# A tanh recurrence written as two activations of ScalarE per step, with a fourth PSUM bank for the first products

## Chip, core and metric

One NeuronCore of a Trainium2 chip runs the whole kernel as one program. The metric is the device time of one execution in microseconds (us). Engines are named as in the profile: PE is TensorE's matmul, PEld its weight load, DVE VectorE, ACT ScalarE, POOL GpSimd, SP SyncE.

## What is computed

A small hybrid block on X of 8 sequences x 512 tokens x 128 features: attention, a mixture of experts (MoE), a recurrence over time, and the same MoE again, each added to the residual stream after a layer norm. The recurrence treats batch rows apart and has 32 states each; its 512 steps must follow one another:

```
x = x + attention(layernorm(x))      # xpos rotation, softmax, decay 0.9**|i-j|
x = x + ffn(layernorm(x))            # 64 routed experts (top 8), 2 shared
x = x + scan(layernorm(x))           # x has shape (8, 512, 128)
x = x + ffn(layernorm(x))

def scan(x):
    Bu = einsum('bsd,nd->bsn', x, B_w) + B_b          # n = 32 states
    Aexp = exp(A)
    state = 0
    for t in range(512):
        state = tanh(state * Aexp + Bu[:, t])
        states[:, t] = state
    return einsum('bsn,en->bse', states, C_w) + C_b + x @ D_w.T + D_b
```

## The kernel before

The program is written engine by engine, with semaphores set out by hand. It begins with the attention of the eight sequences (functions `attention` of each engine). Then come 16 jobs of MoE work: tokens are cut into 8 chunks of 64 time steps (x 8 sequences = 512 tokens, `NC` = 8, `TC` = 64), and a chunk passes through the MoE twice, so job (0, c) is the first pass of chunk c and job (1, c) the second. `JOBS` runs the first pass five chunks ahead of the second.

A job has 20 **slots** (`NH`), one for each 128 hidden units. All engines walk the same list of 320 slots in order. For slot s, in the functions called `main`:

- PE makes the first product of s (`first_product`, three 128x512 matmuls into one of `NHP` = 3 PSUM banks `hid_ps`), and the second product of slot s - 4 (`second_product`): three matmuls with split operands where the slot is in `SPLIT` (half of them), one f32 matmul otherwise.
- ACT applies Silu with bias to the bank (L567), and in `high_part` copies the rounded high part `hid_hi` of slot s - 2 (L576) where that slot is split.
- DVE multiplies slot s - 1 by its gates (L724). POOL or DVE takes the difference `hid_lo` (L492, L732).

Before PE fills a bank of `hid_ps` anew, it waits (`wait_hidden` in `first_product`) until slot s - 3 has been through Silu and, from the fifth slot of a job on, through the gate product.

The recurrence lies in between. One chunk's scan has 64 steps, spread over 29 slots (`STEPS_IN`, `SLOTS_IN`: 9 steps in 4 slots), so the eight scans fill slots 40 to 271 without a break. The function `slots` sets where the steps stand in a queue: the first step of a slot ahead of `main`, the second between `main` and `high_part`, a third behind that, then the other stages. Both step engines use the same places.

A step handles all 8 sequences at once: 4 sequences x 32 states on the 128 partitions, times g = 0, 1 for the two halves. `st[:, c, g, t]` is the state. Before the change one step is one instruction on each of two engines: DVE computes u = st * aexp + bu for both g (L742, 128x2), ACT waits for it and computes tanh(u) into `st` (L580, 128x2), and the next step's L742 waits for that. `bu` lies in PSUM bank 7, four chunks side by side, written by DVE from PE's product (L822). Since the queues run in order, whatever stands behind a waiting L580 on ACT, or behind a waiting L742 on DVE, waits too.

When a scan has ended, PE multiplies the states by C_w (L996, after a wait on `st_ready`) and DVE adds the result to the residual.

Of the kernel before, what the change touches and what calls it, by code (L numbers as in the profile page):

```python
# [8 lines left out]
ALU = mybir.AluOpType  # L9
ACT = mybir.ActivationFunctionType  # L10
AX_X = mybir.AxisListType.X

P = 128
NB, L, D = 8, 512, 128
NE, HE = 64, 32
TC = 64
NC = L // TC
G = NB // 2
# [5 lines left out]

NSB = LAG + 1
NPB = 4
NHP = 3


GC = 4  # L30
# [13 lines left out]
LOWEST = -3.0e38  # L44
# [101 lines left out]
def fills(bank, task, what, c):  # L146

    return FILLS[bank].index((slot(task, what, c), SIDE[bank].index((task, what)), c))
# [6 lines left out]
def program(nc, X, Wqk, Wv, ropes, Dtab, ident, W1, W2, B1, B2, SB2, RW, RB, Acol, BwT, Bb, Ck, CD, DwT,  # L155
            gates, out):
    ctx = ExitStack()
    with ctx:
        def sb(name, shape, dt=F32, within=ctx):
            return within.enter_context(nc.sbuf_tensor(name, shape, dt))  # L160

        def sem(name):
            return ctx.enter_context(nc.semaphore(name))
# [3 lines left out]
        scores_ps, pT_ps, heads_ps = ps[0:2], ps[2:4], ps[4]  # L167
        proj_ps, side_ps = [ps[5], ps[7]], ps[6]

        hid_ps, y_ps, side, bu = ps[0:3], ps[3:5], ps[5:7], ps[7]  # L170


        idn = sb("idn", [P, P])
# [14 lines left out]
        aexp = sb("aexp", [P, 1])  # L188
# [24 lines left out]
        res = sb("res", [P, NC, G, D])  # L213

        st = sb("st", [P, NC, 2, TC])
        u = sb("u", [P, 2])

        attn = ExitStack()
        wqk = sb("wqk", [P, 4, D], within=attn)
# [22 lines left out]
        spread = sb("spread", [P, NGB, GC, 512])  # L242
        lg = sb("lg", [P, 2, G, NE])
        top = sb("top", [P, G, 8])
        th = sb("th", [P, G, NE])
        den = sb("den", [P, G, NE])
        gsum = sb("gsum", [P, G])
        ginv = sb("ginv", [P, G])
        gate = sb("gate", [P, G, NE])
        hid = sb("hid", [P, NSB, 512])  # L250
        hid_hi = sb("hid_hi", [P, NPB, 512], F32R)
        hid_lo = sb("hid_lo", [P, NPB, 512], F32R)
# [46 lines left out]
        lo_pool = sem("lo_pool")  # L299
        used = sem("used")  # L300
        yT_ready = sem("yT_ready")
        u_ready = sem("u_ready")
        st_ready = sem("st_ready")
        st_zero = sem("st_zero")
        stored = sem("stored")
# [23 lines left out]
        def bu_of(c):  # L329

            return bu[:, (c % 4) * 2 * TC:(c % 4 + 1) * 2 * TC]
# [166 lines left out]
        def _(act):  # L498
# [50 lines left out]
                attention(b, True)  # L549
            attention(NB - 1, False)  # L550
            act.wait_ge(w_ffn, ALL_FFN)
            nc.scalar.activation(aexp[:], acol[:], ACT.Exp).then_inc(aexp_ready, 1)
            nc.scalar.copy(onesr[:], ones[:])
            nc.scalar.copy(b2h[:], b2[:])
# [21 lines left out]
                        nc.scalar.copy(hid_hi[:, n % NPB], hid[:, n % NSB]).then_inc(hi_ready, 1)  # L576

            def step(c, t):
                act.wait_ge(u_ready, c * TC + t + 1)
                nc.scalar.activation(st[:, c, :, t], u[:], ACT.Tanh).then_inc(st_ready, 1)  # L580

            def stages(s):
                for i, task in enumerate(("finish1", "finish2")):
# [33 lines left out]
        def _(dve):  # L617
# [114 lines left out]
                        nc.vector.tensor_tensor(hid_lo[:, n % NPB], hid[:, n % NSB], hid_hi[:, n % NPB].bitcast(F32),  # L732
                                                ALU.subtract).then_inc(lo_dve, 1)

            def step(c, t):
                if t == 0:
                    dve.wait_ge(emptied[1], fills(1, "scan_in", "bu", c) + 1)
                if c or t:
                    dve.wait_ge(st_ready, c * TC + t)
                before = st[:, c, :, t - 1] if t else st[:, (c - 1) % NC, :, TC - 1]  # L740
                drive = bu_of(c).rearrange("p (g t) -> p g t", g=2)[:, :, t]
                nc.vector.scalar_tensor_tensor(u[:], before, aexp[:], drive, ALU.mult, ALU.add).then_inc(u_ready, 1)  # L742

            def per_token(cols, n):
                return cols.broadcast_to([P, G, n])

            def stages(s):
# [8 lines left out]
                for i, task in enumerate(("prepare1", "prepare2")):  # L756
                    for c in due(s, task, "stats"):
                        if i == 0:
                            dve.wait_ge(emptied[1], fills(1, task, "heads_transpose", c) + 1)
                        else:  # L760
                            dve.wait_ge(emptied[1], fills(1, "scan_out", "direct", c) + 1)
                        ln_stats(NB + job(i, c), res[:, c])
                    for c in due(s, task, "aggregate"):
                        ln_aggregate(NB + job(i, c))
                    for k in (0, 2):
                        for c in due(s, task, f"apply{k}"):
                            ln_apply(NB + job(i, c), res[:, c], xn, (k, k + 1))
                    for c in due(s, task, "low"):
                        q = job(i, c)
                        dve.wait_ge(xh_ready, q + 1)  # L770
                        nc.vector.tensor_tensor(xl[q % 2][:], xT[:], xh[q % 2][:].bitcast(F32), ALU.subtract).then_inc(xl_ready, 1)
                    for c in due(s, task, "maxima"):
                        before_logits = fills(1, task, "logits", c)
                        dve.wait_ge(filled[1], before_logits + 1)
                        nc.vector.tensor_tensor(lg[:, 0], side[1][:, 0:G * NE].rearrange("p (k e) -> p k e", k=G),
                                                rb[:].rearrange("p (o e) -> p o e", o=1).broadcast_to([P, G, NE]),
                                                ALU.add).then_inc(emptied[1], 1)
                        dve.wait_ge(emptied[1], before_logits + 1)
                        for k in range(G):
                            last = nc.vector.max(top[:, k], lg[:, 0, k])  # L780
                        last.then_inc(route_step, 1)
                    for c in due(s, task, "replace"):
                        dve.wait_ge(route_step, job(i, c) * ROUTE + 1)
                        for k in range(G):
                            last = nc.vector.match_replace(lg[:, 1, k], top[:, k], lg[:, 0, k], LOWEST)
                        last.then_inc(route_step, 1)
                    for c in due(s, task, "below_max"):
                        dve.wait_ge(route_step, job(i, c) * ROUTE + 2)
                        nc.vector.tensor_tensor(lg[:, 0], lg[:, 0], per_token(top[:, :, 0:1], NE), ALU.subtract).then_inc(route_step, 1)
                    for c in due(s, task, "reciprocal"):  # L790
                        dve.wait_ge(gexp_ready, job(i, c) + 1)
                        nc.vector.tensor_scalar(den[:], th[:], -1.0, 1.0, ALU.mult, ALU.add).then_inc(route_step, 1)
                        dve.wait_ge(route_step, job(i, c) * ROUTE + 4)
                        nc.vector.reciprocal(den[:], den[:]).then_inc(route_step, 1)
                    for c in due(s, task, "choose"):
                        r = job(i, c) * ROUTE
                        dve.wait_ge(route_step, r + 5)
                        nc.vector.scalar_tensor_tensor(gate[:], th[:], 1.0, den[:], ALU.add, ALU.mult).then_inc(route_step, 1)
                        dve.wait_ge(route_step, r + 6)
                        nc.vector.scalar_tensor_tensor(gate[:], lg[:, 1], LOWEST, gate[:], ALU.is_le, ALU.mult).then_inc(route_step, 1)  # L800
                    for c in due(s, task, "scale"):
                        r = job(i, c) * ROUTE
                        dve.wait_ge(route_step, r + 7)
                        nc.vector.tensor_reduce(gsum[:], gate[:], AX_X, ALU.add).then_inc(route_step, 1)
                        dve.wait_ge(route_step, r + 8)
                        nc.vector.reciprocal(ginv[:], gsum[:]).then_inc(route_step, 1)
                        dve.wait_ge(route_step, r + 9)
                        nc.vector.tensor_tensor(gate[:], gate[:], per_token(ginv[:].rearrange("p (k o) -> p k o", o=1), NE), ALU.mult).then_inc(route_step, 1)
                for c in due(s, "scan_out", "add"):
                    dve.wait_ge(filled[1], fills(1, "scan_out", "direct", c) + 1)  # L810
                    nc.vector.tensor_tensor(resid(c), side[1][:], resid(c), ALU.add).then_inc(emptied[1], 1)
# [9 lines left out]
                    dve.wait_ge(filled[1], fills(1, "scan_in", "bu", c) + 1)  # L821
                    nc.vector.tensor_scalar(bu_of(c), side[1][:, 0:2 * TC], bb[:], None, ALU.add).then_inc(emptied[1], 1)  # L822

            slots(main, step, low_part, stages)

        @block.tensor
        def _(pe):
            def transpose4(dst, parts):
                for k in range(4):
                    last = nc.tensor.transpose(dst[:, k * P:(k + 1) * P], parts(k), idn[:])  # L830
                return last
# [127 lines left out]
            def stages(s):  # L959
# [22 lines left out]
                for i, task in enumerate(("prepare1", "prepare2")):  # L982
                    for c in due(s, task, "gateT"):
                        pe.wait_ge(route_step, (job(i, c) + 1) * ROUTE)
                        fill(0, task, "gateT", c)
                        transpose4(side[0][0:NE], lambda k: gate[:, k]).then_inc(filled[0], 1)
                for c in due(s, "scan_out", "direct"):
                    fill(1, "scan_out", "direct", c)
                    nc.tensor.matmul(side[1][:], onesr[:], cdhl[:].rearrange("r k d -> r (k d)"), start=True, stop=False)
# [1 line left out]
                        nc.tensor.matmul(side[1][:, k * P:(k + 1) * P], xTs[:, c % NXS, k * P:(k + 1) * P], dwT[:],  # L991
                                         start=False, stop=False)
                for c in due(s, "scan_out", "product"):
                    pe.wait_ge(st_ready, (c + 1) * TC)
                    for k in range(G):
                        last = nc.tensor.matmul(side[1][:, k * P:(k + 1) * P], st[:, c].rearrange("p g t -> p (g t)"),  # L996
                                                ck[:, k], start=False, stop=(k == G - 1))
                    last.then_inc(filled[1], 1)
# [70 lines left out]
```

## Time and profile before

| | before |
|---|---|
| device time, median of 3 runs | 755.62 us (751.85 to 756.3) |
| device time of the profiled execution | 755.88 us |
| its span (first to last instruction) | 754.1 us |
| PE busy / PEld busy | 691.9 us (92%) / 450.3 us |
| DVE busy | 554.7 us (74%), 1755 instructions |
| ACT busy | 459.0 us (61%), 1209 instructions |
| POOL busy | 254.0 us (34%) |
| granted TensorE clock, mean | 0.980 |
| Silu, L567 | 320 instructions |
| tanh of the step, L580 | 512 instructions, 203 ns each |
| u of the step, L742 | 512 instructions, 210 ns each |

Busy time is the time in which an engine has at least one instruction recorded. Two records that follow each other overlap a little, so the time from the start of one instruction to the start of the next, here called its **spacing**, is shorter than its duration. A granted clock of 1.00 is 2.4 GHz on TensorE, 0.50 is 1.2 GHz. The attention takes the span up to about 155 us, the 320 slots the rest. The first step of the recurrence is at 232.7 us, the last ends at 665.8 us; this stretch is called the scan window below.

### The profile page before, as it was taken

Reading aid. Unit: us, or ns where it says so; the run is one execution under the profiler, and the core shown is the slowest. Engines: PE = TensorE matmul, PEld = TensorE weight load, DVE = VectorE, ACT = ScalarE, POOL = GpSimd, SP = SyncE. Lnnn points to the kernel's source line nnn. Section 1 sums busy time; section 2 is a strip of 40 time slices with the busy share of each in tenths; the row PEclk is TensorE's granted clock in tenths of the full one; section 3 lists DMA queues with packets and bytes.
Section 4 is the critical chain, followed back from the end, with each engine's and each line's share of the span. In section 5 each row is a group of like instructions: output and inputs, shape, how many; then the busy total and the mean of one; then the engine's idle time right before and its main releaser. Section 6 shows DMA issues by size and latency. Waiting matters only on the chain.

```text
span 754.1 us, 10170 instructions
## 1 busy us (share of the span) xinstructions
PE 691.9 (92%) x2792; PEld 450.3 (60%) x2792; DVE 554.7 (74%) x1755; ACT 459.0 (61%) x1209; POOL 254.0 (34%) x226
## 2 busy tenths in 40 slices
PE   2899999468999999999999999999999899999996
PEld 1444554245676566656566656666667576677664
DVE  2587776456697878786878787978797868776652
ACT  0336545344667685866586757775868576856563
POOL 0234433013343333433232423342433333424332
PEclk9899999969999999999999999999999999999999
DMA  6600000019476465656547565655666475748490
GB/s 237 182 15 28 14 14 0 0 45 193 93 146 145 93 134 105 130 108 136 101 105 147 115 124 125 127 123 115 123 129 148 90 148 105 155 97 185 99 213 20
DMA packets 54875, 83.21 MB, mean 110 GB/s; under 512 B 6436, under 2 KB 19240, under 8 KB 54440
## 3 DMA queue, kind: packets, MB, share of 16 engines
q1 hardware_dynamic: 54536, 81.12, 50.5%
q10 hardware_dynamic: 288, 1.51, 0.5%
q8 instruction: 20, 0.33, 0.2%
q14 instruction: 31, 0.25, 0.1%
HBM read 78.41 MB, written 4.19 MB: 110 GB/s over the span
## 4 chain that ended last, share of the span: by engine, by line
PE 50%; DVE 20%; ACT 12%; issue 9%; POOL 4%; DMA 3%; SPq 0%; POOLq 0%; DVEq 0%; ACTq 0%
PE bank L933 9%; PE bank L944 5%; PE bank L946 5%; PE bank L945 5%; PE bank L830 4%; ACT bank L567 4%; PE bank L862 4%; DVE u L742 4%; ACT st L580 4%; DVE hid L724 3%; PE bank L930 3%; PE bank L845 3%; PE bank L924 3%; PE bank L925 2%; DVE hid_lo L732 2%
## 5 line engine op out<-in xcount | busy, mean ns | idle before, releaser
L492 POOL TENSOR_TENSOR hid_lo<-hid,hid_hi 128x512 fp32r<-128x512 f32 x112 | 143.8, 1284 | 338.0 <-ACT hid_hi L576 338.0
L567 ACT ACTIVATE bank<-bank,b 128x512 f32<-128x512 f32 x256 | 166.6, 651 | 62.0 <-PE bank L946 61.1
L724 DVE TENSOR_TENSOR hid<-bank,spread 128x512 f32<-128x512 f32 x256 | 174.5, 683 | 36.3 <-ACT bank L567 23.6
L944 PE MATMUL bank<-xh,w1l 128*128 128x512 f32 x320 | 178.8, 559 | 6.7 <-DVE hid L724 6.2
L580 ACT ACTIVATE st<-u 128x2 f32<-128x2 f32 x512 | 104.0, 203 | 111.5 <-DVE u L742 111.0
L933 PE MATMUL bank<-hid,w 128*128 128x512 f32 x320 | 163.1, 591 | 0.0
L742 DVE SCALAR_TENSOR_TENSOR u<-st,aexp,bank 128x2 f32<-128x2 f32 x512 | 107.4, 210 | 70.9 <-ACT st L580 70.5
L946 PE MATMUL bank<-xh,w1h 128*128 128x512 f32 x320 | 126.9, 396 | 0.0
L945 PE MATMUL bank<-xl,w1h 128*128 128x512 f32 x320 | 126.2, 394 | 0.0
L576 ACT CAST hid_hi<-hid 128x512 fp32r<-128x512 f32 x160 | 97.4, 609 | 0.1
L944 PEld LDWEIGHTS bank<-xh,w1l 128*128 128x128 f32 x320 | 60.8, 190 | 48.1 <-DVE hid L724 23.8
L945 PEld LDWEIGHTS bank<-xl,w1h 128*128 128x128 f32 x320 | 61.0, 191 | 30.0 <-issue 25.2
L930 PE MATMUL bank<-hid_lo,w2h 128*128 128x512 f32 x160 | 66.4, 415 | 12.6 <-POOL hid_lo L492 6.3
L946 PEld LDWEIGHTS bank<-xh,w1h 128*128 128x128 f32 x320 | 60.3, 189 | 14.3
L933 PEld LDWEIGHTS bank<-hid,w 128*128 128x128 f32 x320 | 60.2, 188 | 14.5 <-issue 0.5
L924 PE MATMUL bank<-hid_hi,w2l 128*128 128x512 f32 x160 | 66.2, 414 | 0.0
L925 PE MATMUL bank<-hid_hi,w2h 128*128 128x512 f32 x160 | 63.1, 394 | 0.0
L436 POOL TENSOR_TENSOR rstd<-veps,mhalf 128x4 f32<-128x4 f32 x32 | 32.4, 1012 | 88.5 <-DVE veps L629 87.4
L567 ACT ACTIVATE hid<-bank,b 128x512 f32<-128x512 f32 x64 | 43.3, 680 | 9.5 <-PE bank L946 9.0
L930 PEld LDWEIGHTS bank<-hid_lo,w2h 128*128 128x128 f32 x160 | 30.2, 188 | 31.7 <-POOL hid_lo L492 13.8
L732 DVE TENSOR_TENSOR hid_lo<-hid,hid_hi 128x512 fp32r<-128x512 f32 x48 | 41.9, 874 | 8.9 <-ACT hid_hi L576 8.9
L924 PEld LDWEIGHTS bank<-hid_hi,w2l 128*128 128x128 f32 x160 | 30.1, 188 | 13.3 <-issue 3.9
(102 smaller groups left out, 891.1 us busy)
## 6 DMA issues: line engine op xcount, KB each, us to landing
spread<-gates SPq DMA_DIRECT2D x256, 256.0 KB, 9.4
w<-W SPq DMA_DIRECT2D x2, 1280.0 KB, 8.6
xin<-X SPq DMA_DIRECT2D x8, 256.0 KB, 2.8
res<-X SPq DMA_DIRECT2D x16, 128.0 KB, 3.1
gates<-gateT SPq DMA_DIRECT2D x16, 128.0 KB, 2.2
gateT<-gates SPq DMA_DIRECT2D x16, 128.0 KB, 6.2
out<-res SPq DMA_DIRECT2D x16, 128.0 KB, 8.6
rope<-ropes ACTq DMA_DIRECT2D x1, 1024.0 KB, 5.2
```

The lines of the kernel that those rows point to most:

```text
L492: nc.gpsimd.tensor_tensor(hid_lo[:, n % NPB], hid[:, n % NSB], hid_hi[:, n % NPB].bitcast(F32), ALU.subtract).then_inc(lo_pool, 1)
L567: nc.scalar.activation(act_out, hid_ps[n % NHP][:], ACT.Silu, bias=b1[:, j:j + 1]).then_inc(silu_ready, 1)
L576: nc.scalar.copy(hid_hi[:, n % NPB], hid[:, n % NSB]).then_inc(hi_ready, 1)
L580: nc.scalar.activation(st[:, c, :, t], u[:], ACT.Tanh).then_inc(st_ready, 1)
L724: nc.vector.tensor_tensor(hid[:, n % NSB], hid_ps[n % NHP][:], spread[:, r // GC % NGB, r % GC], ALU.mult).then_inc(gated_ready, 1)
L742: nc.vector.scalar_tensor_tensor(u[:], before, aexp[:], drive, ALU.mult, ALU.add).then_inc(u_ready, 1)
L924: nc.tensor.matmul(y[:], w2l[:, cols], high, start=(j == 0), stop=False)
L930: nc.tensor.matmul(y[:], w2h[:, cols], low, start=False, stop=(j == NH - 1)).then_inc(used, 1)
L933: nc.tensor.matmul(y[:], w2[:, cols], hid[:, n % NSB], start=False, stop=(j == NH - 1)).then_inc(used, 1)
L944: nc.tensor.matmul(first[:], w1l[:, cols], xh[q % 2][:], start=True, stop=False)
L945: nc.tensor.matmul(first[:], w1h[:, cols], xl[q % 2][:], start=False, stop=False)
L946: nc.tensor.matmul(first[:], w1h[:, cols], xh[q % 2][:], start=False, stop=True).then_inc(hid_done, 1)
```

## The change

- `step` on DVE is gone, with L742, the tile `u` and its semaphore.
- `step` on ACT issues two activations (128x1) instead of one (128x2), one for each g: tanh(scale * in + bias) with the old state as input, `aexp` (one value per partition) as scale and the column of `bu` for this g and t as bias. The second operand that varies by partition is why g = 0 and g = 1 can't share an instruction. Each waits for the previous step of its own g on ACT's own semaphore. The first step of a chunk also waits until `bu` of the chunk has been written.
- `bu` moves from PSUM bank 7 into SBUF, and that bank becomes the fourth of `hid_ps` (`NHP` = 4).
- PE's wait ahead of L996 counts two increments per step.
- The tile `gate` is dropped and `th` is used in its place. ACT waits once for `consts_ready`.

```diff
-NHP = 3
+NHP = 4
...
-        hid_ps, y_ps, side, bu = ps[0:3], ps[3:5], ps[5:7], ps[7]
+        hid_ps, y_ps, side = ps[0:3] + ps[7:8], ps[3:5], ps[5:7]
...
-        u = sb("u", [P, 2])
+        bu = sb("bu", [P, 512])
...
             def step(c, t):
-                act.wait_ge(u_ready, c * TC + t + 1)
-                nc.scalar.activation(st[:, c, :, t], u[:], ACT.Tanh).then_inc(st_ready, 1)
+                if t == 0:
+                    act.wait_ge(aexp_ready, 1)
+                    act.wait_ge(emptied[1], fills(1, "scan_in", "bu", c) + 1)
+                n = c * TC + t
+                for g in range(2):
+                    if n > 0:
+                        act.wait_ge(st_ready, 2 * n - 1 + g)
+                    before = st[:, c, g, t - 1:t] if t else st[:, (c - 1) % NC, g, TC - 1:TC]
+                    nc.scalar.activation(st[:, c, g, t:t + 1], before, ACT.Tanh, bias=bu_of(c)[:, g * TC + t:g * TC + t + 1],
+                                         scale=aexp[:]).then_inc(st_ready, 1)
...
-            def step(c, t):
-                if t == 0:
-                    dve.wait_ge(emptied[1], fills(1, "scan_in", "bu", c) + 1)
-                if c or t:
-                    dve.wait_ge(st_ready, c * TC + t)
-                before = st[:, c, :, t - 1] if t else st[:, (c - 1) % NC, :, TC - 1]
-                drive = bu_of(c).rearrange("p (g t) -> p g t", g=2)[:, :, t]
-                nc.vector.scalar_tensor_tensor(u[:], before, aexp[:], drive, ALU.mult, ALU.add).then_inc(u_ready, 1)
...
-            slots(main, step, low_part, stages)
+            slots(main, None, low_part, stages)
...
-                    pe.wait_ge(st_ready, (c + 1) * TC)
+                    pe.wait_ge(st_ready, 2 * (c + 1) * TC)
```

The order of the instructions on ACT, some slots into the first scan, in the program before (`bank<-bank,b` is the Silu, `hid_hi<-hid` the copy of the high part):

```order
146 L576 CAST hid_hi<-hid 128x512
147 L580 ACTIVATE st<-u 128x2 x2
148 L567 ACTIVATE bank<-bank,b 128x512
149 L580 ACTIVATE st<-u 128x2 x2
150 L567 ACTIVATE bank<-bank,b 128x512
151 L580 ACTIVATE st<-u 128x2
152 L576 CAST hid_hi<-hid 128x512
153 L580 ACTIVATE st<-u 128x2
154 L567 ACTIVATE bank<-bank,b 128x512
```

And the same place on ACT in the changed program:

```order
146 L577 CAST hid_hi<-hid 128x512
147 L588 ACTIVATE st<-st,bu,aexp 128x1 x4
148 L568 ACTIVATE bank<-bank,b 128x512
149 L588 ACTIVATE st<-st,bu,aexp 128x1 x4
150 L568 ACTIVATE bank<-bank,b 128x512
151 L588 ACTIVATE st<-st,bu,aexp 128x1 x2
152 L577 CAST hid_hi<-hid 128x512
153 L588 ACTIVATE st<-st,bu,aexp 128x1 x2
154 L568 ACTIVATE bank<-bank,b 128x512
```

Nothing has moved on ACT; every L580 has become two instructions with three operands at the same place. On DVE, the stretch of the second prepare job inside the first scans, before:

```order
303 L742 SCALAR_TENSOR_TENSOR u<-st,aexp,bank 128x2
304 L620 BN_STATS stats<-res 128x6 x4
305 L742 SCALAR_TENSOR_TENSOR u<-st,aexp,bank 128x2
306 L724 TENSOR_TENSOR hid<-bank,spread 128x512
307 L742 SCALAR_TENSOR_TENSOR u<-st,aexp,bank 128x2 x2
308 L626 BN_AGGR mv<-stats 128x2 x4
309 L629 TENSOR_SCALAR veps<-mv 128x4
310 L742 SCALAR_TENSOR_TENSOR u<-st,aexp,bank 128x2 x4
```

The same kind of stretch on DVE in the changed program:

```order
233 L733 TENSOR_TENSOR hid<-bank,spread 128x512 x2
234 L629 BN_STATS stats<-res 128x6 x4
235 L733 TENSOR_TENSOR hid<-bank,spread 128x512
236 L635 BN_AGGR mv<-stats 128x2 x4
237 L638 TENSOR_SCALAR veps<-mv 128x4
238 L643 TENSOR_SCALAR xn<-res,mv,rstd 128x128 x2
```

The L742 rows are gone there, and the rest keeps its order.

## Rows read from the trace of the kernel before

**Rows 1.** Busy us of each engine (instructions), clock, DMA, in three stretches
```profile
180.00:232.70 52.70, 52.70 (x226) 37.02 (x226) 42.04 (x108) 32.31 (x55) 19.55 (x17) 1.00 0.56 116
232.70:665.80 433.10, 416.99 (x1758) 282.35 (x1757) 354.83 (x1263) 301.58 (x919) 155.80 (x136) 1.00 0.61 126
665.80:720.00 54.20, 54.20 (x220) 37.60 (x219) 35.14 (x74) 33.02 (x55) 17.97 (x16) 1.00 0.58 122
```

**Rows 2.** The same view, Silu (L567) alone: ACT busy us (instructions), clock, DMA
```profile
232.70:665.80 433.10, 150.99 (x233) 1.00 0.61 126
```

**Rows 3.** Groups on ACT in the scan window: busy us, mean ns | idle before, releaser
```profile
L567 ACT ACTIVATE bank<-bank,b 128x512 f32<-128x512 f32 x185 | 119.6, 646 | 17.7 <-PE bank L946 17.5
L580 ACT ACTIVATE st<-u 128x2 f32<-128x2 f32 x512 | 104.0, 203 | 111.5 <-DVE u L742 111.0
L576 ACT CAST hid_hi<-hid 128x512 fp32r<-128x512 f32 x117 | 71.0, 607 | 0.1
L567 ACT ACTIVATE hid<-bank,b 128x512 f32<-128x512 f32 x48 | 32.5, 678 | 3.1 <-PE bank L946 2.6
L587 ACT ACTIVATE yT<-bank,sb2sum 128x512 f32<-128x512 f32 x12 | 8.2, 685 | 0.0
L597 ACT COPY xT<-bank 128x512 f32<-128x512 f32 x12 | 7.0, 581 | 0.0
L607 ACT COPY gateT<-bank 64x512 f32<-64x512 f32 x11 | 6.3, 573 | 0.0
L601 ACT ACTIVATE th<-lg 128x256 f32<-128x256 f32 x11 | 4.4, 402 | 0.0
L612 ACT COPY xTs<-bank 128x512 f32<-128x512 f32 x7 | 4.0, 573 | 0.0
L593 ACT COPY headc<-heads 128x512 f32<-128x512 f32 x4 | 2.5, 613 | 0.0
```

**Rows 4.** Waits in the scan window: who for whom, us in total, times, longest
```profile
PEld bank L944 <- DVE hid L724: 20.2, 35, 1.6
DVE u L742 <- ACT st L580: 70.5, 193, 2.1
```

**Rows 5.** Timeline of ACT at the first scan's begin: start us, us, what
```profile
236.44 0.69 ACT L567 ACTIVATE hid<-bank,b 128x512 f32<-128x512 f32 x1
237.02 0.20 ACT L580 ACTIVATE st<-u 128x2 f32<-128x2 f32 x1
237.12 0.61 ACT L576 CAST hid_hi<-hid 128x512 fp32r<-128x512 f32 x1
237.63 0.20 ACT L580 ACTIVATE st<-u 128x2 f32<-128x2 f32 x1
...
239.69 0.20 ACT L580 ACTIVATE st<-u 128x2 f32<-128x2 f32 x1 [0.31 <-DVE u L742]
239.80 0.65 ACT L567 ACTIVATE bank<-bank,b 128x512 f32<-128x512 f32 x1
```

**Rows 6.** Groups on ACT in the attention, columns as in rows 3
```profile
L503 ACT ACTIVATE p<-bank,nmax 128x512 f32<-128x512 f32 x32 | 22.0, 688 | 12.7 <-DVE nmax L648 12.6
L508 ACT ACTIVATE p<-p,rinv 128x512 f32<-128x512 f32 x32 | 21.2, 712 | 0.0
...
L516 ACT COPY v<-bank 128x512 f32<-128x512 f32 x8 | 4.7, 591 | 8.3 <-PE bank L853 8.3
```

**Rows 7.** Timeline of ACT in the attention: start us, us, what
```profile
64.28 1.33 ACT L508 ACTIVATE p<-p,rinv 128x512 f32<-128x512 f32 x2
```

**Rows 8.** PE busy us (matmuls), clock, DMA, in four stretches at the attention's end
```profile
130.00:135.00 5.00, 4.20 (x16) 1.00 0.00 0
135.00:140.00 5.00, 2.95 (x12) 1.00 0.00 0
140.00:145.00 5.00, 2.02 (x5) 1.00 0.00 0
145.00:150.00 5.00, 0.63 (x4) 0.72 0.00 0
```

More of the change, by code:

```diff
@@ L248, in program @@
         ginv = sb("ginv", [P, G])
-        gate = sb("gate", [P, G, NE])
         hid = sb("hid", [P, NSB, 512])
@@ L301, in program @@
         yT_ready = sem("yT_ready")
-        u_ready = sem("u_ready")
         st_ready = sem("st_ready")
@@ L551, in _ @@
             act.wait_ge(w_ffn, ALL_FFN)
+            act.wait_ge(consts_ready, 1)
             nc.scalar.activation(aexp[:], acol[:], ACT.Exp).then_inc(aexp_ready, 1)
@@ L797, in stages @@
                         dve.wait_ge(route_step, r + 5)
-                        nc.vector.scalar_tensor_tensor(gate[:], th[:], 1.0, den[:], ALU.add, ALU.mult).then_inc(route_step, 1)
+                        nc.vector.scalar_tensor_tensor(th[:], th[:], 1.0, den[:], ALU.add, ALU.mult).then_inc(route_step, 1)
                         dve.wait_ge(route_step, r + 6)
-                        nc.vector.scalar_tensor_tensor(gate[:], lg[:, 1], LOWEST, gate[:], ALU.is_le, ALU.mult).then_inc(route_step, 1)
+                        nc.vector.scalar_tensor_tensor(th[:], lg[:, 1], LOWEST, th[:], ALU.is_le, ALU.mult).then_inc(route_step, 1)
                     for c in due(s, task, "scale"):
@@ L803, in stages @@
                         dve.wait_ge(route_step, r + 7)
-                        nc.vector.tensor_reduce(gsum[:], gate[:], AX_X, ALU.add).then_inc(route_step, 1)
+                        nc.vector.tensor_reduce(gsum[:], th[:], AX_X, ALU.add).then_inc(route_step, 1)
                         dve.wait_ge(route_step, r + 8)
@@ L807, in stages @@
                         dve.wait_ge(route_step, r + 9)
-                        nc.vector.tensor_tensor(gate[:], gate[:], per_token(ginv[:].rearrange("p (k o) -> p k o", o=1), NE), ALU.mult).then_inc(route_step, 1)
+                        nc.vector.tensor_tensor(th[:], th[:], per_token(ginv[:].rearrange("p (k o) -> p k o", o=1), NE), ALU.mult).then_inc(route_step, 1)
                 for c in due(s, "scan_out", "add"):
@@ L985, in stages @@
                         fill(0, task, "gateT", c)
-                        transpose4(side[0][0:NE], lambda k: gate[:, k]).then_inc(filled[0], 1)
+                        transpose4(side[0][0:NE], lambda k: th[:, k]).then_inc(filled[0], 1)
                 for c in due(s, "scan_out", "direct"):
```

## The prediction

> **What bounds the kernel now.** I read first the busy time by stretches [rows 1]. In the 52.7 us ahead of the recurrence and in the 54.2 us behind it PE is busy all the time, ACT 61% of it: there the slots go as fast as PE lets them. In the scan window PE is still busy 417.0 of 433.1 us, and DVE 354.8, ACT 301.6. So PE is the bound there too, with at most 433.1 - 417.0 = 16 us of open gaps. A wait for the gate product ahead of the first product's weight load sums to 20.2 us [rows 4]; most of it is overlapped by matmuls of before. These 16 to 20 us are all that any relief of DVE or any further PSUM bank can win in this window.
>
> Second, what ACT does with its time in the scan window [rows 3]. It idles 111.5 + 17.7 + 3.1 + 0.1 = 132.4 us, and 111.0 of that is the step waiting for DVE's u. ACT has thus 433.1 - 132.4 = 301 us of occupied time, of which the 512 steps take little: a 128x2 tanh lasts 203 ns, but the next instruction starts 0.10 to 0.11 us after it (237.02 to 237.12, 239.69 to 239.80 [rows 5]). It is this spacing that counts when an in-order engine is full, not the duration.
>
> **The change, part by part.**
>
> DVE loses 512 instructions and the 70.5 us it waited for ACT's tanh [rows 4]. DVE was not the bound (354.8 of 433.1 us [rows 1]), so this is worth only its share of the 16 to 20 us above.
>
> ACT loses 512 spacings of 0.11 us = 56 us and the 111 us of waits, and gets 1024 activations. The question is their spacing. No row of before shows an activation on one column whose scale or bias is read from a tile, nor one with both. I take the fixed part from the 128x2 tanh and the price of a tile operand from large instructions. Bias: Exp from PSUM to SBUF with `nmax` lasts 688 ns against 591 for the copy of `v` on the same route, +97 [rows 6]; `yT` with `sb2sum` 685 against 581 for `xT`, +104 [rows 3]. Scale: L508 from SBUF to SBUF with `rinv` lasts 712 ns [rows 6] against 607 for the cast of `hid_hi` on the same route, +105 [rows 3]. Both show in the spacing as well: two L508 last 1.33 us together [rows 7], so the second starts 1.33 - 0.71 = 0.62 us after the first, where a cast is followed after 0.51 (237.12 to 237.63) [rows 5], +0.11. Silu, with bias, is followed after 0.58 (236.44 to 237.02) [rows 5].
>
> If the two prices add, the spacing of the new activation is 0.11 + 0.09 to 0.11 + 0.09 to 0.11, which I take as 0.30 us, and its duration about 0.40. The bounds of this unknown are 0.11 us (the operands are free on such a short instruction) and 0.40 us (all of its duration, no overlap). I take 0.30, since the large instructions show each operand's price apart, and in the spacing too, and reading a second column from another tile is a second access. 1024 x 0.30 = 307 us.
>
> On this point the Trainium skill ("ScalarE: Activation LUTs", section "What ACT_TABLE_LOAD costs") states a rule for what no row here shows, both operands in one instruction: "each `[128,1]` pointer operand adds ≈ 93 ns", on 186 ns + 0.833 ns per column, and instructions in a row overlap by about 93 ns. An estimate from that page is 186 + 2 x 93 + 1 - 93 = 266 ns of spacing, so 272 us for 1024, and the forecast below would come out 35 us lower, near 834. The rows of this case have 97 to 105 ns in place of its 93, so they agree within about a tenth.
>
> ACT's other work stays. From below: 233 Silu x 0.58 = 135 us, 117 casts x 0.51 = 60 us, and the other 57 instructions last 32.4 us together, less 0.10 of overlap each, 27 us: 222 us [rows 2, 3, 5]. From above: the occupied 301 us less 56 for the steps = 245 us. The difference is small gaps behind instructions that no wait explains. I take the middle, 234.
>
> ACT then needs 234 + 307 = 541 us for the scan window, where PE was done in 433. ACT becomes the bound of these 232 slots, in its queue's order, and the Silu of every slot stands behind the steps. Some idle time will stay, when PE inserts the products of a scan's end or start and Silu runs dry: before, 20 us of ACT's idle time were waits for PE [rows 3]; a third, 7 us, is my value, 0 to 20 the bounds. The window becomes 548 us: +115 us.
>
> Waits within the recurrence: g = 0 of a step waits for g = 0 of the step before. Even where four such activations stand in a row it was issued two spacings, 0.60 us, earlier and is done after about 0.40. I cost this at nothing; with a spacing of 0.11 it would be the tanh's 0.20 us of latency that sets the pace, and only where steps touch. The wait for `bu` at a chunk's begin has three slots of lead, nothing either.
>
> The fourth PSUM bank and `bu` in SBUF: in the scan window PE will wait for ACT in any case, and a bank more only lets it wait one slot later. Outside it PE had no gaps [rows 1]; I allow -2 us there. The waits for the gate product are gone from the path, since slots take longer than DVE needs: that is inside the window's sum already.
>
> Sum, against the profiled execution's 755.9 us (the median of the runs, 755.6, is the same): 755.9 + 115 - 2 = 869 us. The break-even is at a spacing s with 234 + 1024 s = 433, s = 0.194 us: the forecast of slower holds for any spacing above about 0.20.
>
> **The rivals.**
>
> *One price for both operands.* Scale and bias could be fetched together, so that one activation spaces at 0.21. ACT then needs 234 + 215 = 449 us, while PE needs about 417 to 433, and two engines this full in lock step wait for each other now and then, +10: window 459, time 755.9 + 26 = 782 us. For it: rows with one operand can't tell. Against it: the price is the same for scale and for bias, and these are different tiles.
>
> *The operands are free on a single column* (the other side, faster). If the 100 ns are hidden under the fixed part of such a short instruction, s = 0.11, ACT needs 234 + 113 = 347 us, less than PE, the 111 us wait for DVE is gone, and PE loses up to its 16 us of gaps: 740 to 752, say 745 us. It decides at s = 0.194. Against it: the +0.11 us of L508 is fixed cost seen in the spacing, and a fixed cost should not depend on the columns.
>
> *No overlap between them.* Each waits on ACT's own semaphore. If such a wait, though already met, or the fetch of the columns keeps the next activation from starting under the last one, s = 0.40 and ACT needs 234 + 410 = 644 us: 755.9 + 211 - 2 = 965 us. Against it: L580 waited on a semaphore each time and L567 still started 0.11 us behind it [rows 5].
>
> *TensorE's clock falls.* PE will have work for 417 of 548 us, 76%. If the clock went to 1.2 GHz in the window, PE would need 834 us there and the time would be near 1157 us. Against it: the clock stayed at 1.00 in stretches of 84%, 59% and 40% busy and fell only with 13% [rows 8].
>
> **How the numbers follow.** The prices add: 0.78. One price: 0.10. Free: 0.05. No overlap: 0.05. Clock: 0.02. The first case's own range, with s from 0.28 to 0.32 (20 us either way) and the 234 and 7 within their bounds (some 12), is 840 to 895 us, which leaves out about a tenth of it. The range must also take in the second case and what lies between (s between 0.21 and 0.28), so it is 775 to 898 us: 0.70 of the first case's 0.78 and nearly all of the second's 0.10, 0.80 in all. About 1% is what a measurement can tell from no change. Faster by over 1%: 0.04, the case of free operands where it wins over 8 us. Within 1%: 0.02. Slower by over 1%: 0.94.
>
> **What the next profile would show.** L588 with 1024 instructions, each near 400 ns long, starting 0.30 us after one another where four stand in a row. ACT busy close to all of the scan window, PE there near three quarters, with waits of the first product's weight load, or of the second product, for ACT. DVE's busy time down by about 107 us. The stretches outside the window as before, and the clock at 1.00. The prediction is wrong if L588 lasts 200 or 300 ns, if the spacing is not duration less 0.10, or if ACT still idles by more than 20 us in the window.

## The result, and the profile after

The changed kernel takes 828.33 us (median of 4 runs, 824.37 to 829.94) against 754.89 us before: ratio 1.0964, 95% interval 1.0927 to 1.1. It is slower by 73 us. The forecast was 869 us with a range of 775 to 898. Each ratio below is taken against runs of the kernel before that were made beside it; their medians lie between 754.9 and 755.9 us.

The busy time of all engines in three stretches, the changed kernel (columns as in [rows 1]; the second stretch is the scan window, now 233.3 to 739.0 us):

```profile
180.00:233.30 53.30, 53.30 (x230) 37.44 (x229) 41.63 (x109) 32.70 (x55) 19.82 (x18) 1.00 0.56 116
233.30:739.00 505.70, 437.73 (x1757) 276.16 (x1756) 303.63 (x750) 505.26 (x1430) 152.53 (x136) 1.00 0.53 109
739.00:793.00 54.00, 54.00 (x220) 37.46 (x219) 34.80 (x73) 33.08 (x56) 18.01 (x16) 1.00 0.53 113
```

The scan window grew from 433.1 to 505.7 us, by 72.6, which is the whole loss. Outside it the span is 827.0 - 505.7 = 321.3 us, before 754.1 - 433.1 = 321.0. In the window ACT is busy 505.3 of 505.7 us where it was busy 301.6 [rows 1]. DVE gave back 51 us of busy time, and nobody waits for that. The clock is 1.00 in all three.

ACT's groups in the window, the changed kernel, against [rows 3]:

```profile
L588 ACT ACTIVATE st<-st,bu,aexp 128x1 f32<-128x1 f32 x1024 | 358.5, 470 | 0.0
L568 ACT ACTIVATE bank<-bank,b 128x512 f32<-128x512 f32 x184 | 134.1, 729 | 0.4 <-PE bank L946 0.4
L577 ACT CAST hid_hi<-hid 128x512 fp32r<-128x512 f32 x117 | 81.7, 698 | 0.0
L568 ACT ACTIVATE hid<-bank,b 128x512 f32<-128x512 f32 x48 | 36.2, 755 | 0.0
```

All idle time but 0.4 us is gone: the 111.5 us of waits for u, and the 20.8 us for PE too. Every duration has grown, the cast's from 607 to 698 ns though nothing about it changed. Durations therefore mislead here. A record that has no wait ahead of it begins under the one before, and the longer it lasts, the more of it lies under its neighbours: at 419.49 us a cast lasts 0.72 us, and the next instruction still starts 0.51 us after it, as it does behind a cast of 0.61 us. Why the records become longer is not shown. The spacing shows the cost. Timeline of ACT, changed kernel (start us, us, what):

```profile
305.44 0.61 ACT L577 CAST hid_hi<-hid 128x512 fp32r<-128x512 f32 x1
305.95 1.22 ACT L588 ACTIVATE st<-st,bu,aexp 128x1 f32<-128x1 f32 x4
307.07 0.64 ACT L568 ACTIVATE bank<-bank,b 128x512 f32<-128x512 f32 x1
307.64 1.21 ACT L588 ACTIVATE st<-st,bu,aexp 128x1 f32<-128x1 f32 x4
308.76 0.64 ACT L568 ACTIVATE bank<-bank,b 128x512 f32<-128x512 f32 x1
```

Four step activations occupy 307.07 - 305.95 = 1.12 us, 0.28 each. 1024 x 0.28 = 287 us; the rest of the window is 505.7 - 287 - 0.4 idle = 218 us for ACT's other work. Both numbers come back in the experiments.

Who waits now, in the changed kernel's window (who for whom, us in total, times, longest):

```profile
POOL hid_lo L492 <- ACT hid_hi L577: 343.0, 81, 6.7
DVE hid L733 <- ACT bank L568: 112.6, 88, 2.8
PEld bank L930 <- POOL hid_lo L492: 53.0, 56, 1.2
...
PEld bank L924 <- ACT hid_hi L577: 33.8, 54, 1.3
```

Everybody stands behind ACT, directly or through POOL's subtraction, which can't begin before ACT's cast. The chain that ended last says it in one line for the changed kernel: `ACT 53%; PE 28%`, with L588 alone at 36%; before it was PE 50%, DVE 20%, ACT 12%.

### The profile page after: what moved, and what is told of

It reads as the page before. It is cut to its first block, busy times and chain, and to the rows that moved or that the text cites. A ratio compares the mean times of both kernels' runs of the same rounds, so it can differ in the third digit from the quotient of the medians.

```text
span 827.0 us, 10172 instructions
## 1 busy us (share of the span) xinstructions
PE 713.8 (86%) x2792; PEld 445.5 (54%) x2792; DVE 502.8 (61%) x1243; ACT 663.4 (80%) x1721; POOL 251.1 (30%) x226
## 4 chain that ended last, share of the span: by engine, by line
ACT 53%; PE 28%; issue 9%; POOL 3%; DVE 3%; DMA 2%; POOLq 0%; SPq 0%; ACTq 0%; DVEq 0%
ACT st L588 36%; ACT hid_hi L577 6%; ACT bank L568 6%; PE bank L933 5%; PE bank L862 3%; PE bank L845 3%; PE bank L944 3%; PE bank L946 3%; PE bank L945 2%; PE bank L830 2%; ACT hid L568 2%; PE bank L930 1%; PE bank L924 1%; PE bank L925 1%; POOL rstd L436 1%
## 5 line engine op out<-in xcount | busy, mean ns | idle before, releaser
L588 ACT ACTIVATE st<-st,bu,aexp 128x1 f32<-128x1 f32 x1024 | 358.5, 470 | 0.0
L568 ACT ACTIVATE bank<-bank,b 128x512 f32<-128x512 f32 x256 | 182.0, 711 | 45.2 <-PE bank L946 44.5
L577 ACT CAST hid_hi<-hid 128x512 fp32r<-128x512 f32 x160 | 108.2, 676 | 0.0
L930 PE MATMUL bank<-hid_lo,w2h 128*128 128x512 f32 x160 | 72.1, 451 | 39.9 <-POOL hid_lo L492 29.4
L924 PE MATMUL bank<-hid_hi,w2l 128*128 128x512 f32 x160 | 70.1, 438 | 13.1 <-ACT hid_hi L577 12.3
L741 DVE TENSOR_TENSOR hid_lo<-hid,hid_hi 128x512 fp32r<-128x512 f32 x48 | 44.2, 920 | 50.8 <-ACT hid_hi L577 50.8
L568 ACT ACTIVATE hid<-bank,b 128x512 f32<-128x512 f32 x64 | 47.2, 738 | 7.0 <-PE bank L946 7.0
L521 ACT COPY heads<-bank 128x512 f32 (+1 forms) x8 | 4.7, 586 | 42.3 <-PE bank L876 42.3
```

Of the source, the lines that this page charges most:

```text
L568: nc.scalar.activation(act_out, hid_ps[n % NHP][:], ACT.Silu, bias=b1[:, j:j + 1]).then_inc(silu_ready, 1)
L588: nc.scalar.activation(st[:, c, g, t:t + 1], before, ACT.Tanh, bias=bu_of(c)[:, g * TC + t:g * TC + t + 1], scale=aexp[:]).then_inc(st_rea ...
L924: nc.tensor.matmul(y[:], w2l[:, cols], high, start=(j == 0), stop=False)
L930: nc.tensor.matmul(y[:], w2h[:, cols], low, start=False, stop=(j == NH - 1)).then_inc(used, 1)
```

## The experiments

**What sets the spacing: operands, dependence, or their number.** The theory: each step activation occupies ACT for a fixed part plus a price for each operand column, and the window is ACT's occupied time or PE's floor, whichever is longer. The first rival: the pace is that of the chain from state to state. Here the input is a constant, and the wait goes with it:

```diff
-                    if n > 0:
-                        act.wait_ge(st_ready, 2 * n - 1 + g)
-                    before = st[:, c, g, t - 1:t] if t else st[:, (c - 1) % NC, g, TC - 1:TC]
+                    before = mhalf[:, g:g + 1]
```

> The changed kernel, but each step's input is a constant column instead of the state of the step before, and the wait on ACT's own semaphore goes with it: 1024 activations with both operands that depend on nothing before them. The recurrence isn't computed. Theory (each activation occupies ACT for 0.28 us because of its two operands): spacing 0.28 us and 826 to 832 us, as changed. Rival (the wait for the state of the step before, in a chain of about 0.4 us, or the semaphore itself, sets the pace): spacing nearer 0.10 to 0.20, 750 to 790 us.

Measured: 827.91 us, as changed. ACT's timeline without the recurrence:

```profile
304.28 0.65 ACT L586 ACTIVATE st<-mhalf,bu,aexp 128x1 f32<-128x1 f32 x2
304.84 0.41 ACT L608 ACTIVATE th<-lg 128x256 f32<-128x256 f32 x1
```

Two activations in 0.56 us, again 0.28 each. At this spacing neither the dependence nor the waits on ACT's own semaphore have a part in the time. Next, one operand less:

```diff
-                                         scale=aexp[:]).then_inc(st_ready, 1)
+                                         scale=1.0).then_inc(st_ready, 1)
```

> The changed kernel with scale 1.0 in place of the aexp column, so each activation reads one operand column (the bias); the factor exp(A) is left out of the recurrence. Theory (the two operands' prices add, about 0.09 to 0.10 each): the spacing falls from 0.28 to 0.18 or 0.19, ACT needs 218 + 1024 x 0.185 = 407 us, less than PE, and the time is 745 to 762 us. Rival (one price for whatever number of operands): spacing 0.28 and 828 us.

Measured: 753.96 us, ratio 0.9994 (0.9971 to 1.0016): 74 us less than the changed kernel, for the scale column alone. ACT's timeline with the bias only, and its window:

```profile
301.54 1.22 ACT L588 ACTIVATE st<-st,bu 128x1 f32<-128x1 f32 x6
302.65 0.64 ACT L568 ACTIVATE bank<-bank,b 128x512 f32<-128x512 f32 x1
```

```profile
233.30:662.90 429.60, 410.36 (x1753) 282.79 (x1752) 295.85 (x750) 413.42 (x1428) 155.88 (x136) 1.00 0.61 128
```

Six take 1.11 us, 0.185 each. The rival with one price for both is out. One part of what I expected was wrong: ACT is not clear of the bound here. It is busy 413 of 429.6 us, 6 more than 218 + 1024 x 0.185 = 407, and PE 410. Both are nearly full, and each still waits for the other now and then. That this equals the kernel before is a coincidence, not a floor, as the next run shows. Neither operand:

```diff
-                    nc.scalar.activation(st[:, c, g, t:t + 1], before, ACT.Tanh, bias=bu_of(c)[:, g * TC + t:g * TC + t + 1],
-                                         scale=aexp[:]).then_inc(st_ready, 1)
+                    nc.scalar.activation(st[:, c, g, t:t + 1], before, ACT.Tanh, scale=1.1).then_inc(st_ready, 1)
```

> The changed kernel with neither operand column: tanh(1.1 x state) with a fixed scale, no bias, same waits on ACT's own semaphore, 1024 activations of one column. The recurrence's input and exp(A) are left out. Theory (0.09 us for each operand on a fixed part of 0.10): spacing 0.10 us where ACT has other work, two of a step 0.10 apart, duration 0.19 to 0.20; ACT needs 218 + 1024 x 0.10 = 320 us, PE sets the window at its floor: 745 to 757 us. Rival (the own-semaphore waits or the count of activations carry part of the price): spacing 0.15 or more, and then the operands would be cheaper than 0.09 each.

Measured: 729.23 us, ratio 0.9652 (0.9624 to 0.968). The spacing is as expected, the time is not: it lies 16 us under the range I gave. ACT's timeline and the window without operands:

```profile
301.49 0.28 ACT L588 ACTIVATE st<-st 128x1 f32<-128x1 f32 x2
301.67 0.61 ACT L577 CAST hid_hi<-hid 128x512 fp32r<-128x512 f32 x1
302.18 0.29 ACT L588 ACTIVATE st<-st 128x1 f32<-128x1 f32 x2
302.38 0.67 ACT L568 ACTIVATE hid<-bank,b 128x512 f32<-128x512 f32 x1
302.95 0.75 ACT L588 ACTIVATE st<-st 128x1 f32<-128x1 f32 x6
```

```profile
231.70:636.60 404.90, 403.73 (x1750) 283.77 (x1749) 300.60 (x749) 338.11 (x1428) 157.01 (x136) 1.00 0.64 134
```

Two activations take 0.18 to 0.20 us, 0.10 each (in a row of six the dependence shows, six last 0.75 us). So the spacing is 0.10, 0.185 and 0.28 us with none, one and both: about 0.09 each, added. ACT is busy 338 us, 18 more than the 320 expected, as in such rows it keeps the pace of the dependence. And PE can do the window in 404.9 us, busy 403.7 of it. So its floor is at least 28 us under the 433 of before, and the busy 417.0 [rows 1] had stalls inside it. PE's timeline in the kernel before, and then without operands:

```profile
300.32 0.39 PE L945 MATMUL bank<-xl,w1h 128*128 128x512 f32 x1
300.55 0.40 PE L946 MATMUL bank<-xh,w1h 128*128 128x512 f32 x1
300.85 0.50 PE L924 MATMUL bank<-hid_hi,w2l 128*128 128x512 f32 x1
301.19 0.40 PE L925 MATMUL bank<-hid_hi,w2h 128*128 128x512 f32 x1
```

```profile
300.23 0.40 PE L944 MATMUL bank<-xl,w1h 128*128 128x512 f32 x1
300.47 0.39 PE L945 MATMUL bank<-xh,w1h 128*128 128x512 f32 x1
300.70 0.40 PE L923 MATMUL bank<-hid_hi,w2l 128*128 128x512 f32 x1
300.93 0.39 PE L924 MATMUL bank<-hid_hi,w2h 128*128 128x512 f32 x1
```

These records last 0.39 to 0.50 us, but the next can start 0.23 us after one has begun. Before, the same matmuls start 0.23, 0.30 and 0.34 us apart, and the busy time shows no gap. In the whole window the durations sum to 644 us before and to 640 without operands (1758 and 1750 records): the records are hardly shorter, they follow each other more closely. Last, both operands, but one 128x2 activation per step:

```diff
-                for g in range(2):
...
+                nc.scalar.activation(st[:, c, :, t], before, ACT.Tanh, bias=bu_of(c)[:, t:t + 1],
+                                     scale=aexp[:]).then_inc(st_ready, 1)
```

> The changed kernel with one activation of 128x2 per step, with both operand columns; the second half of the batch is given the bias of the first, so its input is wrong. It has the prices of the operands, but 512 times. Theory (occupied time of ACT): ACT needs 218 + 512 x 0.28 = 361 us, PE sets the window again, 745 to 757 us. Rival (the state's chain on ACT, 0.4 us from one step to the next, holds the window wherever steps stand in a row): 765 us or more, with ACT idle before the steps.

Measured: 742.79 us, ratio 0.9803 (0.9765 to 0.9841), 2 us below the theory's range. ACT's timeline with one activation a step:

```profile
300.62 1.23 ACT L587 ACTIVATE st<-st,bu,aexp 128x2 f32<-128x2 f32 x3
301.76 0.64 ACT L568 ACTIVATE bank<-bank,b 128x512 f32<-128x512 f32 x1
302.33 0.38 ACT L587 ACTIVATE st<-st,bu,aexp 128x2 f32<-128x2 f32 x1
302.61 0.61 ACT L577 CAST hid_hi<-hid 128x512 fp32r<-128x512 f32 x1
```

One alone is followed after 0.28 us; three in a row last 1.23 = 2 x 0.42 + 0.39, since each waits for the tanh before it. The rival's chain exists, but only there. The price of the change is thus that of two operand columns, paid twice per step because the bias column differs between the halves. With one instruction the time is 13 us under the kernel before (755.86 us), but half the batch then has the wrong bias, so that is no version that one could use.

**Is it ACT's occupied time?** The cast of `hid_hi` goes to DVE, which has 200 us idle in the window. The lines that leave ACT's `high_part` and enter DVE's `low_part`:

```diff
-                        nc.scalar.copy(hid_hi[:, n % NPB], hid[:, n % NSB]).then_inc(hi_ready, 1)
...
+                        nc.vector.tensor_scalar(hid_hi[:, n % NPB], hid[:, n % NSB], 1.0, 0.0, ALU.mult, ALU.add).then_inc(hi_ready, 1)
```

> The changed kernel with the cast of hid_hi (117 in the scan window, 0.51 us spacing each, 59 us) moved from ACT to DVE, which has 200 us idle there. Theory (ACT's occupied time sets the window): the window falls from 505.7 us to 447 plus waits that appear, 447 to 460, the time to 770 to 785 us. Rival (something else, such as the chain from cast through POOL to PE, would hold it): 800 us or more.

Measured: 780.09 us, ratio 1.0349 (1.0308 to 1.039). The busy time in the scan window of this run (columns as in [rows 1]):

```profile
233.80:685.50 451.70, 417.21 (x1756) 287.83 (x1755) 327.90 (x869) 445.66 (x1312) 161.87 (x136) 0.98 0.59 122
```

The steps now run from 233.8 to 685.5 us, 452 us, against the 505.7 us of before this edit: 54 of the 59 us came back, and ACT is still the fullest engine, busy 445.7 us. Among the variants of the change that leave nothing out it is the fastest, and it is still slower than the kernel before.

**The PSUM bank and the place of bu.** The changed kernel with bank 7 unused:

```diff
-NHP = 4
+NHP = 3
```

> The changed kernel with three banks for the first products and bank 7 left unused. Theory (ACT is the bound of the scan window at 505.7 us, so PE's banks don't matter): 826 to 832 us, ACT idle in the window under 5 us. Rival: the fourth bank hides part of a larger loss: 838 us or more, ACT waiting for first products.

Measured: 828.32 us, the same, ACT idle 0.4 us before Silu. The same edit on the run with the bias only:

> after_bias_only (scale 1.0, factor exp(A) left out) with three banks in place of four. There ACT isn't the bound, so here the fourth bank could show what it is worth. Theory (PE was near its floor before, the bank is worth under 1%): 750 to 762 us against 754.0 with four. Rival (the bank matters once the wait for DVE's u is gone): 765 us or more.

Measured: 754.85 us, ratio 0.9988 (0.9964 to 1.0013), against 753.96 with four banks. No difference; but ACT too is nearly full there (busy 413 us of the same 429.6 us with either number of banks), so what the bank is worth where PE alone is the bound has not been measured. The bank half of the change by itself, on the kernel before:

```diff
-NHP = 3
+NHP = 4
...
-        hid_ps, y_ps, side, bu = ps[0:3], ps[3:5], ps[5:7], ps[7]
+        hid_ps, y_ps, side = ps[0:3] + ps[7:8], ps[3:5], ps[5:7]
...
+        bu = sb("bu", [P, 512])
```

> The step stays on DVE and ACT as before; only bu moves to SBUF (with th in place of gate, which makes room) and the fourth PSUM bank goes to the first products. Theory: this half of the change helps a little or not at all. PE had 16 us of gaps in the scan window before, and 20.2 us of weight-load waits for the gate product: 740 to 756 us, the wait of the first product for the gate product gone. Rival: the bank half of the change costs something (gates or bu in another place): over 760 us.

Measured: 797.21 us, ratio 1.0563 (1.0525 to 1.0601). The theory fell: this half of the change costs 42 us by itself, as the rival had it, which leaves open whether it is the bank or the place of `bu`. The step's group on DVE in the kernel before, then the two step groups of this run:

```profile
L742 DVE SCALAR_TENSOR_TENSOR u<-st,aexp,bank 128x2 f32<-128x2 f32 x512 | 107.4, 210 | 70.9 <-ACT st L580 70.5
...
L742 DVE SCALAR_TENSOR_TENSOR u<-st,aexp,bu 128x2 f32<-128x2 f32 x512 | 169.4, 331 | 60.7 <-ACT st L580 59.4
L580 ACT ACTIVATE st<-u 128x2 f32<-128x2 f32 x512 | 104.5, 204 | 167.7 <-DVE u L742 167.6
```

L742 has become longer by 121 ns on average, 62 us in all, and ACT waits 57 us more for it. The least, the median and the longest last 123, 220 and 1276 ns, so few are very long. One of them, in the timeline of all engines of this run:

```profile
307.84 1.27 POOL L492 TENSOR_TENSOR hid_lo<-hid,hid_hi 128x512 fp32r<-128x512 f32 x1 [5.29 <-ACT hid_hi L576]
...
308.03 1.10 DVE L742 SCALAR_TENSOR_TENSOR u<-st,aexp,bu 128x2 f32<-128x2 f32 x1
309.06 0.41 DVE L804 TENSOR_REDUCE gsum<-th 128x4 f32<-128x256 f32 x1
...
309.17 0.20 ACT L580 ACTIVATE st<-u 128x2 f32<-128x2 f32 x1 [0.75 <-DVE u L742]
```

POOL's subtraction ends at 307.84 + 1.27 = 309.11 us, and L742, begun at 308.03, ends at 309.13. 77 of the 512 are over 0.3 us, each over an operation of POOL that had begun first: the subtraction in 63 cases, its work on the gates in the others. Before, with `bu` in PSUM and the same work on POOL, none was (longest 220 ns), though 109 of them ran wholly inside such a subtraction. The Trainium skill ("SBUF — State Buffer", section "Who interferes with whom") says that a VectorE instruction with two SBUF inputs contends with a GpSimd instruction that reads SBUF, and that one of them blocks until the other is done. The trace agrees: the longest is 1.276 us, POOL's subtraction 1.285. Whether the bank has a part in it:

> As the kernel before, with three banks, and only bu moved from PSUM to SBUF (th in place of gate to make room). With the fourth bank too it took 797.2 us, and L742 on DVE had records up to 1276 ns, each over an operation of POOL. Theory (the step on DVE, with both inputs in SBUF, is held until POOL's 1.28 us subtraction ends; the bank has no part in it): 793 to 803 us, L742 again with some 70 to 80 long records. Rival (the fourth bank, through PE running further ahead, causes the loss): 750 to 760 us, L742 at most 220 ns.

Measured: 798.05 us, ratio 1.0564 (1.0538 to 1.0591), with `bu` in SBUF and three banks; 79 long records. So the bank has no part in the 42 us, and the move of `bu` costs them. The run also has `th` in place of `gate`, which no run takes apart; PE and its weight load wait 9.8 us for `th` in it and waited 6.9 us for `gate` before, so little can come from there. And that it is POOL, with four banks and all subtractions on DVE:

```diff
-LO_POOL = (1, 5, 7, 10, 12, 15, 17)
+LO_POOL = ()
```

> As dve_step_4banks, with bu in SBUF and four banks, but all subtractions for hid_lo on DVE and none on POOL. Theory (POOL's subtraction holds L742): no record of L742 in the scan window longer than 0.25 us, except a few at POOL's rarer work (rstd, xh, gate parts); the time itself is loaded by 112 further DVE operations of 0.68 us (76 us, of which some 110 us of DVE's idle time can take a part): 760 to 790 us, under the 797.2. Rival (L742 is long because of where bu lies, whatever POOL does): long records stay, over 800 us.

```profile
L742 DVE SCALAR_TENSOR_TENSOR u<-st,aexp,bu 128x2 f32<-128x2 f32 x512 | 122.6, 239 | 50.1 <-ACT st L580 49.5
```

The long records fell from 77 to 23, all 23 over POOL's rarer work (L474, L480, L482), and L742's mean to 239 ns. That POOL's operations make the long records is shown. That these make up the 42 us is argued, from the 62 us by which L742 grew and the 57 us more that ACT waited: the time of this run, 789.03 us (ratio 1.0461, 1.0429 to 1.0493), says little, since DVE carries 112 more operations.

**A version that beats both?** With 28 us between what PE can do and the kernel before, I tried to run DVE's u under ACT's large instructions. In the kernel before, ACT's places for the steps move one later:

```diff
+                main(s)
+                for c, t in steps[:1]:
+                    step(c, t)
+                late(s)
+                for c, t in steps[1:2]:
+                    step(c, t)
+                stages(s)
+                for c, t in steps[2:]:
+                    step(c, t)
```

> The kernel before, where only ACT's queue is changed: each tanh of a slot stands one place later than DVE's u (the first behind Silu, the second behind the cast of hid_hi, the third behind the stages), so that DVE's part runs under ACT's large instruction. after_no_operands showed that PE can do the scan window in 405 us where the steps cost little, against 433 before, so 28 us are to be had. Theory (the 111 us for which ACT waits for u hold up Silu and cost part of these 28 us): ACT's wait for u falls by a third or more, the time to 735 to 750 us. Rival (the chain of 512 round trips merely moves, and DVE, whose next u now waits for a later tanh, holds up the gate products): 754 us or more.

Measured: 786.48 us, ratio 1.0396 (1.0365 to 1.0428), a clear miss. Waits of this run, over its whole span:

```profile
ACT st L593 <- DVE u L755: 128.2, 217, 3.4
...
DVE u L755 <- ACT st L593: 86.2, 226, 1.7
...
PEld bank L957 <- DVE hid L737: 51.2, 76, 2.7
```

Both directions of waiting grew (111.0 to 128.2, 70.5 to 86.2), and PE's weight load waits 51.2 us for gate products, which stand behind u on DVE; over the whole span of the kernel before it is 23.8 us (in the scan window alone 48.1 against 20.2 [rows 4]). The same with the third tanh ahead of the stages:

> As tanh_one_place_later, but the third tanh of a slot stands ahead of the stages. Theory: within 5 us of that run, slightly slower, as the third tanh waits for its u right behind the second. Rival: faster by 3 us or more, if the copies in the stages held up DVE's next u there.

Measured: 789.1 us, ratio 1.0421 (1.0382 to 1.046), as expected and within noise of the run before it. Of the versions that leave nothing out, none beats the kernel before; what holds back the last 28 us stays open.

## Why the prediction was right, and where it was off

- **ACT becomes the bound of the scan window: right.** Busy 505.3 of 505.7 us; moving 59 us of its work away gave back 54. The direction rested on this.
- **The prices of the two operands add: right, and mis-sized a little.** Forecast 0.30 us of spacing, measured 0.28 (0.10, 0.185, 0.28 with none, one, both). 1024 x 0.02 = 20 us too much. I had taken the price as 0.09 to 0.11 from durations of large instructions, and it is 0.09. The Trainium skill ("ScalarE: Activation LUTs", section "What ACT_TABLE_LOAD costs") has about 93 ns for each, which the runs confirm. The estimate from that page in the prediction has an error of addition: 186 + 2 x 93 + 1 - 93 is 280 ns, not 266, so 287 us for the 1024 activations and not 272, and the forecast with it 849 us and not 834. Added rightly, this estimate from the page gives just the 0.28 us that the trace shows. That 834 stands so near the 828 measured is luck: the slip made up for most of the next two terms.
- **ACT's other work, 234 us: too high by 16.** Measured 218, even under my bound from below (222), though the 218 moves by 5 if the spacing is 0.005 us off. The small gaps, of which I had taken half, are no work: they close when the queue is full. The middle was the wrong value to take for an engine about to be the bound.
- **7 us of idle time left on ACT: measured 0.4.** These three terms, 20 + 16 + 7, are the 43 us between the forecast window of 548 and the 505.7 measured. All three erred to the same side, and the time lies 12 us under the 840 to 895 us that the case of adding prices had for itself. The stated range holds it only because it reaches down to the rival of one price, which the runs ruled out.
- **-2 us outside the window: measured +0.3.** Too little to matter.
- **Waits on ACT's own semaphore at nothing: right** (827.9 us without them).
- **Break-even at a spacing of 0.194 us: near the truth, by luck.** With 0.185 us the time was 753.96 us, ratio 0.9994. But the sum 234 + 1024 s = 433 was not borne out: the other work was 16 us less, and in its place the window held 16 us in which ACT waited. The two errors about cancel.
- **"At most 16 us of gaps", and with it 740 to 752 us for the rival of free operands: wrong.** With the operands left out it took 729 us. The step that failed read PE's busy share as its need. PE's busy time in the window fell from 417.0 to 403.7 us for the same work (8 of 1758 records fewer), and rose to 437.7 in the changed kernel. A matmul's record lasts longer than its spacing, so a short delay leaves no gap between two records. The range did not rest on this rival, which had a chance of 0.05.
- **bu's move to SBUF costed at nothing: right for the changed kernel, but only by its cover.** With the step on ACT there is no L742 to be held. Left on DVE, the move alone costs 43 us, which I had not seen.
- **What the profile would show.** L588 has 1024 instructions. Its mean is 470 ns, not about 400; the least is 372. The spacing was to be the duration less 0.10, and anything else a sign of being wrong: that fits the least, and misses the mean by 0.09 us. The sign was badly chosen, since the duration grows and the spacing doesn't. PE is busy 87% rather than three quarters. DVE's busy time is down by 51.9 us (554.7 to 502.8) rather than 107, which was a sum of durations; records on DVE overlap too, so part of these 107 us was busy time of the next record as well. I had heeded that on ACT and not here; nothing else rested on it.

## What to carry to other kernels

Moving an operation into the scale and bias of an activation is not free: each column operand took 0.09 us of ACT's time, and one that differs between halves splits the instruction. Before such a change, sum the spacings, not the durations, of all that stands in that engine's queue, with the gaps left out, and compare with the present bound; then get the bound's own floor from a run in which the suspect work is cheap. When a tile moves from PSUM to SBUF, look at which VectorE instructions then read two SBUF tiles while GpSimd is at work.

## What was not expected of the hardware

A 128x2 operation of DVE took up to 1276 ns instead of 210 when its second input lay in SBUF rather than PSUM and POOL was in a 128x512 subtraction or its work on the gates: 77 of 512 were held, and the kernel took 42 us longer. ACT's records grew when its queue was full, the same cast from 607 to 698 ns, while its spacing stayed at 0.51 us. And PE's busy time hides short stalls: a 128x512 matmul lasts 0.39 us in the trace, and the next can start 0.23 us after it has begun.
